# A vision tower's q/k features in three blocks of 128, and its expert stage with three weight sets and a resident bias table

## The chip, the cores and the metric

The kernel runs on one core of a Trainium2 chip. Its engines work side by side: TensorE (PE) multiplies, VectorE (DVE), ScalarE (ACT) and GpSimd (POOL) do the elementwise work, SyncE (SP) issues most DMAs. The metric is device time in microseconds (us) of one execution; the number given for a kernel is the median of its runs.

## The reference

A tower of three parts over 16 images of 3x64x64 pixels, 256 tokens an image, 192 features a token, all in f32:

```
h = tokens(x)                                   # 3 patch sizes along a Hilbert curve, fused to 192 features
q, k, v = split(layernorm(h) @ w_qkv)           # 12 heads of 16
a = softmax(q @ k.T / 4) @ v                    # per image and head, 256 x 256 scores
h = h + layernorm(a @ w_out + b_out) * g + b
xn = layernorm(h)
probs = softmax(xn @ Wr.T)                      # 16 experts, the best 2 of each token
y = sum over the token's 2 experts e of probs[e] * (gelu(xn @ W1[e] + b1[e]) @ W2[e] + b2[e])   # 192 -> 768 -> 192
out = h + (xn + y)
```

## The kernel before

The program is written engine by engine: each engine has its own list of work in a fixed order, and semaphores tie the lists together. After the tokeniser (to about 93 us of the span) a loop of 16 steps runs the attention, one image a step. Within a step the work of three images is interleaved: attention of image i, the q/k/v features of image i+1, and the closing layers of image i-1.

**q and k.** Scores are computed in bf16 with both operands split into three parts (a high, a middle and a low part), so that the sum of six products keeps f32 precision. `f_qk` on PE (L802 to L809) makes the features of q, then later those of k, as two halves of 96 rows side by side, 96x512, in the PSUM bank M0. ACT copies them to bf16 (the high part, L1032; for q with the scale 1/4), DVE subtracts it (L1180), ACT makes the middle part (L1038), POOL the low one (L1327). The three parts lie feature-major on 96 partitions; scores need them head-major, 16 feature rows times part on partitions and 12 heads on the free axis. So SP stores them into the DRAM array `qk_d` ("qk_parts", `st_qk`, L658) and loads them back rearranged (`ld_qk`): for q three DMAs of 3, 2 and 1 parts (L671), for k six DMAs of one part each (L666). Three further rows of the q operand carry the negated row maximum, loaded by `a_mx` (L650) from `nmT` for each half of the heads. SP's list within a step is: max rows of the first half, q store, q loads, k store, max rows of the second half, k loads. The scores (`a_s`, L828) of a step's four groups of three heads give the maxima (DVE L1188); `a_st` (L849) computes the scores again, transposed, with the maximum subtracted by those three rows; then come exponentials (ACT L1055) and the product with v (L860).

**Experts.** After the routing, the token rows are sorted by expert into 79 tiles of 128 rows; a tile holds rows of one expert. POOL gathers a tile's rows from DRAM (`x2_rows`) with an indirect DMA. PE transposes them (`rows_T`, L390, 96 features in each of two halves), multiplies with W1 (`up`, L401 and L402: 6 blocks of 128 features, each from two matmuls, over 96 rows and over 97, where the 97th row is the bias against a row of ones), and with W2 (`down`, L412). ACT applies GELU to 128x768 at once (L439), DVE adds the second bias (L563), POOL scatters the rows to DRAM. PE's order is up(t+1), rows_T(t+2), down(t). SP loads the weights of tile t into one of two buffer sets by t mod 2 (`moe_loads`, L330 to L342), and skips the load when tile t-2 had the same expert. The loops over tiles are hardware loops of four tiles a turn. A tail gathers each token's two rows and adds them.

PSUM is one tile `BK` of 8 banks, which is why most rows of PE name it; most SBUF buffers are cut from one allocation and are called `shared`.

Of the kernel before, what the change touches and what calls it, by code (L numbers as in the profile page):

```python
# [15 lines left out]
def vit_tower(nc, x0, x1, x2, w0t, w1t, w2t, b012, wft, bf, idx0, idx1, idx2, w_qkv, w_out, b_out, ln_g, ln_b,  # L16
# [24 lines left out]
    X0, X1, X2 = GP * C0, GP * C1, GP * C2  # L41
    NX1, NX2 = X1 // KH, X2 // P
# [12 lines left out]
    x2_d = nc.dram_tensor("x2_rows", ((NT + 1) * P, E), fp32).ap()  # L55
# [6 lines left out]
    qk_d = nc.dram_tensor("qk_parts", (2, 2, NPART, E, T), bf16).ap()  # L62
# [4 lines left out]
    with ctx:  # L67
# [47 lines left out]
        def carve(memory, size):  # L115
# [3 lines left out]
            def part(shape, dt=fp32):  # L119
# [11 lines left out]
                if len(shape) == 2:  # L131
# [22 lines left out]
        qk = early([KH, 2, NPART, 2, T], bf16)  # L154
        qkr = [early([KH, 2 * T]) for which in range(2)]
# [15 lines left out]
        w2f = sb("w2f", [P, NX2, E])  # L171
# [22 lines left out]
        padrow = sb("padrow", [P, E])  # L194
# [40 lines left out]
        w1b = [late([KH + 1, 2, FF]) for p in range(2)]  # L235
        w2b = [late([P, FC, E]) for p in range(2)]
        b2b = [late([P, E]) for p in range(2)]
        NB = 4
        xt = [late([P, E]) for b in range(NB)]
# [4 lines left out]
        xtT = [late([KH + 1, 2, P]) for p in range(2)]  # L244
        hT = [late([P, FF]) for p in range(2)]
# [6 lines left out]
        H = [BK[:, 2 * p:2 * p + 2, :].rearrange("p b n -> p (b n)")[:, 0:FF] for p in range(2)]  # L252
# [10 lines left out]
                 "m_x0 m_x1 m_x2 m_x3 m_wa0 m_wa1 m_wb0 m_wb1 m_b0 m_b1 m_tr m_xT m_s1 m_gelu m_s2 m_y "  # L263
                 "m_sc0 m_sc1 m_sc2 m_sc3 ld_p0 ld_p1 ld_p2 ld_p3 ld_p4 ld_p5 ld_p6 ld_p7 c_first c_out "
                 "out_done").split()
# [46 lines left out]
        def tile_at(k, n):  # L312

            return k + n // 4, n % 4

        def moe_loads(sp):
            sp.wait_ge(s["r_tab"], 1)
            def expert(t):
                return sp.value_load(tab[0:1, ds(t, 1)], min_val=0, max_val=NE - 1)  # L319

            def fresh(t):

                if isinstance(t, int) and t < 2:
                    return None
                return sp.value_load(r_new[0:1, ds(t, 1)], min_val=0, max_val=1)  # L325

            def first(t, p):
                e, new = expert(t), fresh(t)
                wait_prev(sp, s["m_s1"], t - 1)
                sp.dma_start(w1b[p][0:KH, :, :], ew1[ds(e, 1), :, :].rearrange("a (c p) f -> p (a c) f", p=KH),  # L330
                             cond=new) \
                    .then_inc(s[f"m_wa{p}"], 16)
                sp.dma_start(w1b[p][KH:KH + 1, 1, :], eb1[ds(e, 1), :], cond=new).then_inc(s[f"m_wa{p}"], 16)

            def second(t, p):
                e, new = expert(t), fresh(t)
                wait_prev(sp, s["m_s2"], t - 1)
                sp.dma_start(w2b[p][:, :, :], ew2[ds(e, 1), :, :].rearrange("a (c p) d -> p (a c) d", p=P),
                             cond=new) \
                    .then_inc(s[f"m_wb{p}"], 16)  # L340
                wait_prev(sp, s["m_y"], t - 1)
                sp.dma_start(b2b[p][:, :], eb2[ds(e, 1), :].rearrange("a d -> (a d)").partition_broadcast(P),  # L342
                             cond=new) \
                    .then_inc(s[f"m_b{p}"], 16)


            first(0, 0)
            for t in range(2):
                first(t + 1, (t + 1) % 2)
                second(t, t % 2)  # L350
            with sp.Fori(0, (NTILE - 3) // 4) as k:
                for j in range(4):
                    first(4 * k + j + 3, (j + 1) % 2)
                    second(4 * k + j + 2, j % 2)
            second(NTILE - 1, (NTILE - 1) % 2)
# [14 lines left out]
        def moe_tensor(pe):  # L370
# [5 lines left out]
            for c in range(PAIRS // CG):  # L376
                pe.wait_ge(s["oh_lo"], c + 1)
                pe.wait_ge(s["oh_id"], c + 1)
                for g in range(CG):
                    last = nc.tensor.matmul(BK[:, 0, 0:NTILE], oh_lo[c % 2][:, g, :], oh_v[c % 2][:, g, :],  # L380
                                            start=(c == 0 and g == 0), stop=(c == PAIRS // CG - 1 and g == CG - 1))
                last.then_inc(s["oh_pe"], 1)
            pe.wait_ge(s["r_meta"], 1)

            def rows_T(q, r):
                t, p = 4 * q + r, r % 2
                pe.wait_ge(s[f"m_x{r}"], 16 * q + 16)
                wait_prev(pe, s["m_xT"], t - 1)
                for c in range(2):
                    last = nc.tensor.matmul(XT[p][0:KH, c * P:(c + 1) * P], xt[r][:, c * KH:(c + 1) * KH],  # L390
                                            ident[:, :], start=True, stop=True, is_transpose=True)
                last.then_inc(s["m_tr"], 1)

            def up(q, r):
                t, p = 4 * q + r, r % 2
                pe.wait_ge(s["m_xT"], t + 1)
                pe.wait_ge(s[f"m_wa{p}"], 64 * q + 32 * (r // 2) + 32)
# [8 lines left out]
            def down(q, r):  # L406
                t, p = 4 * q + r, r % 2
                pe.wait_ge(s["m_gelu"], t + 1)
                pe.wait_ge(s[f"m_wb{p}"], 32 * q + 16 * (r // 2) + 16)
                wait_prev(pe, s["m_y"], t - 1)  # L410
                for c in range(FC):
                    last = nc.tensor.matmul(Y[p], hT[p][:, c * P:(c + 1) * P], w2b[p][:, c, :],  # L412
                                            start=(c == 0), stop=(c == FC - 1))
                last.then_inc(s["m_s2"], 1)

            rows_T(0, 0)
            rows_T(0, 1)
            up(0, 0)
            up(0, 1)
            rows_T(0, 2)  # L420
            down(0, 0)
            with pe.Fori(0, (NTILE - 3) // 4) as k:
                for j in range(4):
                    up(*tile_at(k, j + 2))
                    rows_T(*tile_at(k, j + 3))
                    down(*tile_at(k, j + 1))
            up(*tile_at(0, NTILE - 1))
            down(*tile_at(0, NTILE - 2))
            down(*tile_at(0, NTILE - 1))

        def moe_scalar(act):
# [3 lines left out]
            def gelu(q, r):  # L435
                t, p = 4 * q + r, r % 2
# [4 lines left out]
            for t in range(3):  # L441
                gelu(0, t)
            with act.Fori(0, (NTILE - 3) // 4) as k:
                for j in range(4):
                    gelu(*tile_at(k, j + 3))

        def moe_vector(dve):
# [12 lines left out]
            for p in range(2):  # L460
                V.memset(xtT[p][KH:KH + 1, :, :], 1.0)
# [20 lines left out]
            V.tensor_copy(r_pad[:, :], padid_i[:, :])  # L482
            V.tensor_copy(r_id[:, 0, :], tokid_i[:, :])
# [37 lines left out]
            for c in range(PAIRS // CG):  # L521
                b, at = c % 2, slice(c * CG, (c + 1) * CG)
                if c == 2:
# [5 lines left out]
                    V.tensor_tensor(r_new[:, 2:NTILE], r_tf[:, 2:NTILE], r_tf[:, 0:NTILE - 2], ALU.not_equal)  # L529
                    V.tensor_copy(tab[:, :], r_tf[:, :]).then_inc(s["r_tab"], 1)  # L530
                if c >= 2:
# [19 lines left out]
            def rows_T(q, r):  # L551
# [892 lines left out]
```

## Time and profile before

| | us |
|---|---|
| median of 3 runs | 991.75 (985.94 to 997.18) |
| profiled execution, its own time | 988.53 |
| its span, first to last instruction | 986.7 |
| PE busy | 812.8 (82%) |
| ACT / DVE / POOL busy | 276.9 / 389.3 / 396.8 |
| mean granted clock of PE | 0.917 of full speed |

The busy times are sums over the whole span, in which three stages differ: attention until about 490 us, experts from 566 to 952, a tail of DMA and DVE behind it. A granted clock of 1.00 is full speed (2.4 GHz), 0.50 the lower level (1.2 GHz). "f32 x2" in a row of matmuls counts passes: an f32 matmul takes two.

### The profile page before, as it was taken

The page shows a single profiled execution, that of the slowest core. Times are in us where ns is not written, and L with a number is a line of the kernel's source. Part 1 is how long each engine was busy: PE and PEld are TensorE (multiplying, and loading weights), DVE is VectorE, ACT ScalarE, POOL GpSimd, SP SyncE. Part 2 cuts the span into 40 slices and gives each one's busy share as a digit, 9 for nine tenths or more (in the row PEclk, how much of TensorE's full clock was granted, in tenths as well). Part 3 has the DMA queues.
Part 4 walks back from the last instruction along what each step waited for, and adds up shares of the span by engine and source line. Part 5 has one row for each costly group of instructions (what it writes and reads, how often), then busy time and mean ns, then how long its engine had stood idle before and what let it go on. Part 6 is the DMA issues. An engine that isn't in the chain of part 4 may idle for free.

```text
span 986.7 us, 18452 instructions
## 1 busy us (share of the span) xinstructions
PE 812.8 (82%) x5953; PEld 690.8 (70%) x5953; DVE 389.3 (39%) x818; ACT 276.9 (28%) x400; POOL 396.8 (40%) x569
## 2 busy tenths in 40 slices
PE   1675788988999999987514799999999999999960
PEld 1553556666666666664314799999999999999960
DVE  3102455666666666664279411111111111111118
ACT  0121444555555555553210011111111111111100
POOL 6731244444444444543413523444343444333310
PEclk9985999999999999998755599999999999999985
DMA  7613333333333333332021165235277556465129
GB/s 212 82 19 73 74 74 73 74 74 73 73 73 76 81 73 80 84 74 43 1 128 50 43 160 145 81 102 144 64 207 198 155 145 177 122 173 162 42 72 332
DMA packets 84201, 103.25 MB, mean 105 GB/s; under 512 B 14686, under 2 KB 69838, under 8 KB 83980
## 3 DMA queue, kind: packets, MB, share of 16 engines
q1 hardware_dynamic: 75020, 84.98, 34.1%
q0 software_dynamic: 9152, 17.90, 6.7%
q8 instruction: 15, 0.25, 0.1%
q14 instruction: 14, 0.11, 0.0%
HBM read 139.96 MB, written 25.36 MB: 168 GB/s over the span
## 4 chain that ended last, share of the span: by engine, by line
PE 39%; DVE 6%; SPq 2%; DMA 1%; issue 1%; POOL 1%; ACT 0%; DVEq 0%; POOLq 0%
PE BK L412 15%; PE BK L401 10%; PE BK L402 10%; DVE hr L581 2%; PE BK L380 2%; PE BK L390 2%; DMA shared<-eb 1%; SPq L319 0%; DMA shared<-pair_rows 0%; SPq L325 0%; DVE pixels L533 0%; DMA shared<-x_rows,shared 0%; DVE shared L492 0%; DVE shared L525 0%; DMA pair_rows<-shared 0%
## 5 line engine op out<-in xcount | busy, mean ns | idle before, releaser
L401 PE MATMUL BK<-shared 96*128 96x128 f32 x948 | 184.8, 276 | 0.4 <-DMA shared<-eb 0.4
L402 PE MATMUL BK<-shared 97*128 97x128 f32 x948 | 184.4, 276 | 0.0
L439 ACT ACTIVATE shared<-BK 128x768 f32<-128x768 f32 x79 | 64.0, 810 | 383.7 <-PE BK L402 383.7
L412 PE MATMUL BK<-shared 128*128 128x192 f32 x948 | 167.8, 325 | 0.3 <-DMA shared<-ew 0.3
L610 POOL DMA_INDIRECT pair_rows<-shared x79 | 78.0, 987 | 215.7 <-DVE shared L563 211.5
L412 PEld LDWEIGHTS BK<-shared 128*128 128x128 f32 x948 | 152.9, 189 | 0.5 <-DMA shared<-ew 0.5
L401 PEld LDWEIGHTS BK<-shared 96*128 96x128 f32 x948 | 148.5, 192 | 1.3 <-issue 1.0
L402 PEld LDWEIGHTS BK<-shared 97*128 97x128 f32 x948 | 144.8, 192 | 0.0
L1188 DVE TENSOR_REDUCE negmax<-BK 128x6 f32<-128x1536 f32 x64 | 112.2, 1753 | 24.2 <-PE BK L828 22.9
L555 DVE COPY shared<-BK 96x256 f32<-96x256 f32 x79 | 33.3, 421 | 203.3 <-PE BK L390 203.3
L1055 ACT ACTIVATE shared<-BK 128x1536 f32<-128x1536 f32 x64 | 92.5, 1446 | 22.2 <-PE BK L849 21.6
L604 POOL DMA_INDIRECT shared<-x_rows,shared x79 | 76.7, 971 | 30.2 <-issue 23.4
L860 PE MATMUL BK<-shared,v 128*32 128x256 f32 x768 | 68.5, 387 | 14.4 <-ACT oT L1061 14.4
L563 DVE TENSOR_TENSOR shared<-BK,shared 128x192 f32<-128x192 f32 x79 | 28.2, 357 | 128.4 <-PE BK L412 128.4
L808 PE MATMUL BK<-x1T,wqkv 96*96 96x256 f32 x256 | 66.5, 406 | 8.0 <-DVE shared L1180 7.3
L828 PE MATMUL BK<-shared 96*128 96x256 bf16 x384 | 55.7, 284 | 16.9 <-DMA shared<-qk_parts 13.1
L1337 POOL TENSOR_TENSOR nm<-negmax,ones 128x12 bf16<-128x12 f32 x32 | 6.7, 211 | 141.2 <-DVE negmax L1188 141.2
L828 PEld LDWEIGHTS BK<-shared 96*128 96x128 bf16 x384 | 36.1, 101 | 35.4 <-DMA shared<-qk_parts 11.7
L849 PE MATMUL BK<-shared 99*128 99x256 bf16 x384 | 53.4, 276 | 9.0 <-ACT shared L1055 9.0
L808 PEld LDWEIGHTS BK<-x1T,wqkv 96*96 96x96 f32 x256 | 41.8, 173 | 23.7 <-DVE shared L1180 10.8
L860 PEld LDWEIGHTS BK<-shared,v 128*32 128x32 f32 x768 | 25.4, 109 | 44.3 <-ACT oT L1061 22.9
L1327 POOL TENSOR_TENSOR shared<-shared 96x512 bf16<-96x512 f32 x32 | 36.8, 1152 | 34.2 <-ACT shared L1038 34.2
(166 smaller groups left out, 1023.2 us busy)
## 6 DMA issues: line engine op xcount, KB each, us to landing
shared<-ew SPq DMA_DIRECT2D x158, 576.0 KB
shared<-qk_parts SPq DMA_DIRECT2D x112, 96.0 KB, 3.3
qk_parts<-shared SPq DMA_DIRECT2D x32, 288.0 KB, 2.9
shared<-eb SPq DMA_DIRECT2D x79, 96.0 KB
shared<-qk_parts SPq DMA_DIRECT2D x16, 288.0 KB, 3.9
shared<-qk_parts SPq DMA_DIRECT2D x16, 192.0 KB, 4.2
x_rows<-xrow SPq DMA_DIRECT2D x1, 3072.0 KB, 8.7
xrow<-pair_rows SPq DMA_DIRECT2D x8, 384.0 KB, 8.3
```

The lines of the kernel that those rows point to most:

```text
L401: nc.tensor.matmul(o, w1b[p][0:KH, 0, c * P:(c + 1) * P], xtT[p][0:KH, 0, :], start=True, stop=False)
L402: last = nc.tensor.matmul(o, w1b[p][:, 1, c * P:(c + 1) * P], xtT[p][:, 1, :], start=False, stop=True)
L412: last = nc.tensor.matmul(Y[p], hT[p][:, c * P:(c + 1) * P], w2b[p][:, c, :], start=(c == 0), stop=(c == FC - 1))
L439: nc.scalar.activation(hT[p][:, :], H[p], ACT.Gelu).then_inc(s["m_gelu"], 1)
L604: nc.gpsimd.indirect_dma_start(xt[t % NB][:, :], None, x2_d, bass.IndirectOffsetOnAxis(t_src[:, t:t + 1], 0)) \
L610: nc.gpsimd.indirect_dma_start(pair_d, bass.IndirectOffsetOnAxis(t_dst[:, t:t + 1], 0), ysum[t % NB][:, :], None).then_inc(s[f"m_sc{t % NB ...
L808: last = nc.tensor.matmul(M0[0:KH, h * T:(h + 1) * T], wqkv[:, c, at:at + KH], x1T[:, c, :], start=(c == 0), stop=(c == 1))
L828: last = nc.tensor.matmul(S[:, a, t * T:(t + 1) * T], qs[p][0:KS, h, t * P:(t + 1) * P], ks[p][0:KS, h, :], start=True, stop=True)
L849: last = nc.tensor.matmul(ST[:, a, t * T:(t + 1) * T], ks[p][:, h, t * P:(t + 1) * P], qs[p][:, h, :], start=True, stop=True)
L860: last = nc.tensor.matmul(M1[32 * a:32 * a + 32, 0:T], v[p][:, t, HU * u + a, :], pT[u % 2][:, a, t * T:(t + 1) * T], start=(t == 0), stop ...
L1055: nc.scalar.activation(pT[u % 2][:, :, :], ST[:, :, :], ACT.Exp).then_inc(s["act_exp"], 1)
L1188: nc.vector.tensor_reduce(negmax[:, :, HU * u:HU * u + HU].rearrange("p t h -> p h t"), S[:, :, :].rearrange("p a (t k) -> p a t k", t=TT) ...
```

## The change

Attention: q and k together are 384 features, now three blocks of 128 rows. The first piece (STAGE 0) makes two blocks, which are all of q and a third of k; the second makes the last block. Parts lie on 128 partitions, `qk_d` holds q and k in one array of 2E rows per part, and the first piece is stored by two DMAs. The scale is multiplied into the weights once. Experts: three weight sets; W1 is split into its first 128 rows (`w1a`) and its last 64 rows, which are copied once at the start into a second DRAM array with the two halves of the features under each other on 128 rows (`w1c_d`, loaded as `w1c`). Of the matmuls over 64 rows those of the first three blocks use array rows 0 to 63, the others rows 64 to 127, in turn. Token rows are 256 wide, with the last 64 features twice. The first bias is a table `b1t` with one column for each block and tile, made once after the routing, and GELU is applied in six pieces with it. A load is skipped when tile t-3 had the same expert. The loops over tiles are written out.

```diff
+    QC = 2 * E // P
+    STAGE = (slice(0, 2), slice(2, QC))
-    qk_d = nc.dram_tensor("qk_parts", (2, 2, NPART, E, T), bf16).ap()
+    qk_d = nc.dram_tensor("qk_parts", (2, NPART, 2 * E, T), bf16).ap()
+    KR, HC = E - P, FC // 2
+    w1c_d = nc.dram_tensor("up_rest", (NE, P, FF // 2), fp32).ap()
+    NW = 3
...
+        def chosen(t):
+            e = sp.value_load(tab[0:1, t:t + 1], min_val=0, max_val=NE - 1)
+            new = None if t < NW else sp.value_load(r_new[0:1, t:t + 1], min_val=0, max_val=1)
+            return e, new
+        def first(t, e, new):
+            w = t % NW
+            wait_prev(sp, s["m_s1"], t - NW + 1)
+            sp.dma_start(w1a[w][:, :], ew1[ds(e, 1), 0:P, :].rearrange("a k f -> (a k) f"), cond=new) \
+                .then_inc(s[f"m_wa{w}"], 16)
+            sp.dma_start(w1c[w][:, :], w1c_d[ds(e, 1), :, :].rearrange("a k f -> (a k) f"), cond=new) \
+                .then_inc(s[f"m_wa{w}"], 16)
...
+            for c in range(FC):
+                last = nc.tensor.matmul(BK[:, 1, c * NTILE:(c + 1) * NTILE], b1r[:, c * P:(c + 1) * P], b1e[:, :],
+                                        start=True, stop=True)
...
                 for c in range(FC):
-                    o = H[p][:, c * P:(c + 1) * P]
-                    nc.tensor.matmul(o, w1b[p][0:KH, 0, c * P:(c + 1) * P], xtT[p][0:KH, 0, :], start=True, stop=False)
-                    last = nc.tensor.matmul(o, w1b[p][:, 1, c * P:(c + 1) * P], xtT[p][:, 1, :],
-                                            start=False, stop=True)
+                    nc.tensor.matmul(H[p][c], w1a[w][:, c * P:(c + 1) * P], xtT[p][:, 0, :],
+                                     start=(c % HC == 0), stop=False, skip_group_check=True)
+                for c in range(HC):
+                    for h in range(2):
+                        k = slice(h * KR, (h + 1) * KR)
+                        last = nc.tensor.matmul(H[p][h * HC + c], w1c[w][k, c * P:(c + 1) * P], xtT[p][k, 1, :],
+                                                start=False, stop=True, skip_group_check=True)
...
-                nc.scalar.activation(hT[p][:, :], H[p], ACT.Gelu).then_inc(s["m_gelu"], 1)
+                for c in range(FC):
+                    last = nc.scalar.activation(hT[p][:, c * P:(c + 1) * P], H[p][c], ACT.Gelu, bias=b1t[:, c, t:t + 1])
+                last.then_inc(s["m_gelu"], 1)
...
-                    V.tensor_tensor(r_new[:, 2:NTILE], r_tf[:, 2:NTILE], r_tf[:, 0:NTILE - 2], ALU.not_equal)
+                    V.tensor_tensor(r_new[:, NW:NTILE], r_tf[:, NW:NTILE], r_tf[:, 0:NTILE - NW], ALU.not_equal)
...
-                sp.dma_start(qk_d[p, which].rearrange("b (c r) t -> r b c t", r=KH), qk[:, which, :, :, :]) \
-                    .then_inc(s[f"st_qk{p}"], 16)
+                for c in range(QC)[STAGE[which]]:
+                    sp.dma_start(qk_d[p][:, c * P:(c + 1) * P, :].rearrange("b r t -> r b t"), qk[:, :, c, :]) \
+                        .then_inc(s[f"st_qk{p}"], 16)
...
             def ld_qk(p, m, which):
-                sp.wait_ge(s[f"st_qk{p}"], 32 * m + 16 * which + 16)
-                src = qk_d[p, which]
+                sp.wait_ge(s[f"st_qk{p}"], 16 * QC * m + 16 * range(QC)[STAGE[which]].stop)
+                src = qk_d[p][:, which * E:(which + 1) * E, :]
...
+            for h in range(2):
+                sp.dma_start(w1c_d[:, h * KR:(h + 1) * KR, :], ew1[:, P:E, h * (FF // 2):(h + 1) * (FF // 2)]) \
+                    .then_inc(s["st_w1c"], 16)
...
+            rows = x2_d[0:NTOK, :].rearrange("(p t) e -> p t e", t=NT)
+            sp.dma_start(rows[:, :, 0:E], xrow[:, :, :]).then_inc(s["st_x2"], 16)
+            sp.dma_start(rows[:, :, E:2 * P], xrow[:, :, P:E]).then_inc(s["st_x2"], 16)
...
-                for h in range(2):
-                    at = which * E + h * KH
-                    for c in range(2):
-                        last = nc.tensor.matmul(M0[0:KH, h * T:(h + 1) * T], wqkv[:, c, at:at + KH], x1T[:, c, :],
-                                                start=(c == 0), stop=(c == 1))
+                for c in range(QC)[STAGE[which]]:
+                    for k in range(2):
+                        last = nc.tensor.matmul(M0[:, c % 2 * T:(c % 2 + 1) * T], wqkv[:, k, c * P:(c + 1) * P],
+                                                x1T[:, k, :], start=(k == 0), stop=(k == 1))
```

The loads of q and k themselves (the `dma_start` calls behind `src`) read as they did; what changes is the array that `src` names, and with it the pattern that the DMA reads. On SP, in one step of the attention, the DMAs stood like this before ("48x3072" is 48 rows of 3072 elements; in brackets the semaphores an issue waits for):

```order
L658 DMA qk_parts<-shared 96x6x256 [waits pool_q3,ld_const]
L671 DMA shared<-qk_parts 48x3072 [waits st_qk1]
L671 DMA shared<-qk_parts 32x3072
L671 DMA shared<-qk_parts 16x3072
L658 DMA qk_parts<-shared 96x6x256 [waits pool_k3,ld_const]
L650 DMA shared<-nmT 3x6x256 [waits act_nmT]
L666 DMA shared<-qk_parts 16x3072 [waits st_qk1]
L666 DMA shared<-qk_parts 16x3072 x5
```

And in the changed kernel, in the same place on SP:

```order
L664 DMA qk_parts<-shared 128x3x256 [waits pool_q3,ld_const]
L664 DMA qk_parts<-shared 128x3x256
L677 DMA shared<-qk_parts 48x1x3072 [waits st_qk1]
L677 DMA shared<-qk_parts 32x1x3072
L677 DMA shared<-qk_parts 16x3072
L664 DMA qk_parts<-shared 128x3x256 [waits pool_k3,ld_const]
L656 DMA shared<-nmT 3x6x256 [waits act_nmT]
L672 DMA shared<-qk_parts 16x3072 [waits st_qk1]
L672 DMA shared<-qk_parts 16x3072 x5
```

The order of the steps is the same and the first piece has two stores. The loads of three and of two parts are no longer one plain list of rows: within a part the 16 rows follow one another 6 KB apart, as before, but from part to part the array jumps by 2E rows instead of E, so that the pattern read is 3 (or 2) times 16 rows.

On PE, one tile of the expert stage before:

```order
L401 MATMUL BK<-shared 128x128
L402 MATMUL BK<-shared 128x128
...
L401 MATMUL BK<-shared 128x128
L402 MATMUL BK<-shared 128x128
L390 MATMUL BK<-ident,shared 96x128 x2
L412 MATMUL BK<-shared 128x192 x6
```

And in the changed kernel:

```order
L411 MATMUL BK<-shared 128x128 x6
L416 MATMUL BK<-shared 128x128 x6
L401 MATMUL BK<-ident,shared 128x128 x2
L426 MATMUL BK<-shared,pixels 128x192 x6
```

The six matmuls over 128 rows (L411) now stand together, and the six over 64 rows (L416) behind them; transposes and the down projection follow as they did.

## Rows read from the trace of the kernel before

**Rows 1.** Stretches of the stages: length, busy us (instructions) of each engine, clock, DMA.

```profile
200.00:300.00 100.00, 90.71 (x698) 63.83 (x697) 64.11 (x129) 52.77 (x80) 46.71 (x93) 1.00 0.35 76
600.00:700.00 100.00, 100.00 (x783) 100.00 (x782) 15.93 (x42) 16.29 (x21) 39.80 (x41) 1.00 0.37 105
```

**Rows 2.** The page's groups: busy us, mean ns of one, idle before, its releaser.

```profile
L401 PE MATMUL BK<-shared 96*128 96x128 f32 x948 | 184.8, 276 | 0.4 <-DMA shared<-eb 0.4
L412 PE MATMUL BK<-shared 128*128 128x192 f32 x948 | 167.8, 325 | 0.3 <-DMA shared<-ew 0.3
L828 PE MATMUL BK<-shared 96*128 96x256 bf16 x384 | 55.7, 284 | 16.9 <-DMA shared<-qk_parts 13.1
```

**Rows 3.** PE's timeline in one expert tile: start us, length us, passes.

```profile
698.53 0.39 PE L401 MATMUL BK<-shared 96*128 96x128 f32 x2
...
701.21 0.38 PE L390 MATMUL BK<-ident,shared 128*96 128x128 f32 x2
701.43 2.12 PE L412 MATMUL BK<-shared 128*128 128x192 f32 x12
703.39 0.38 PE L401 MATMUL BK<-shared 96*128 96x128 f32 x2
```

**Rows 4.** Timeline of one attention step; in brackets idle before and its releaser.

```profile
333.72 0.83 PE L828 MATMUL BK<-shared 96*128 96x256 bf16 x6 [0.20 <-DMA shared<-qk_parts]
...
347.20 1.15 POOL L1327 TENSOR_TENSOR shared<-shared 96x512 bf16<-96x512 f32 x1
...
352.94 0.82 PE L849 MATMUL BK<-shared 99*128 99x256 bf16 x6
...
357.39 0.83 PE L828 MATMUL BK<-shared 96*128 96x256 bf16 x6 [0.27 <-DMA shared<-qk_parts]
```

**Rows 5.** SP's DMA issues in that step: k store, k loads.

```profile
348.43 0.32 SPq L658 DMA_DIRECT2D qk_parts<-shared  x1
...
351.44 2.61 SPq L666 DMA_DIRECT2D shared<-qk_parts  x6
```

**Rows 6.** PE's timeline where 32-column matmuls (L860) stand between whole-array ones.

```profile
310.89 1.06 PE L860 MATMUL BK<-shared,v 128*32 128x256 f32 x12
311.88 0.64 PE L722 MATMUL BK<-ident,xn 128*96 128x128 f32 x4
312.44 0.55 PE L722 MATMUL BK<-ident,oT 96*128 96x96 f32 x4
```

**Rows 7.** ACT's timeline: a copy of 256 columns, and the GELU of a tile.

```profile
333.92 0.37 ACT L1061 ACTIVATE oT<-BK 96x256 f32<-96x256 f32 x1
...
701.49 0.81 ACT L439 ACTIVATE shared<-BK 128x768 f32<-128x768 f32 x1 [4.13 <-PE BK L402]
```

**Rows 8.** DMA in the stretch in which the first weights arrive.

```profile
537.50:545.00 7.50, 6.33 (x30) 6.36 (x31) 7.23 (x5) 0.00 (x0) 5.39 (x3) 0.50 0.95 249
```

**Rows 9.** DMA in three stretches: nmT's load alone, the q loads, the tail.

```profile
342.50:342.65 0.15, 0.15 (x2) 0.14 (x1) 0.15 (x1) 0.00 (x0) 0.15 (x1) 1.00 0.19 51
346.60:349.70 3.10, 3.10 (x29) 2.03 (x28) 2.31 (x9) 1.77 (x4) 2.47 (x6) 1.00 0.97 199
960.00:986.70 26.70, 0.00 (x0) 0.00 (x0) 21.89 (x64) 0.00 (x0) 0.00 (x0) 0.50 0.94 335
```

**Rows 10.** SP and PE at the first image, PE at two later ones, one slow stretch.

```profile
80.99 1.24 SPq L671 DMA_DIRECT2D shared<-qk_parts  x3
...
87.02 2.62 SPq L666 DMA_DIRECT2D shared<-qk_parts  x6
...
92.80 1.46 PE L828 MATMUL BK<-shared 96*128 96x256 bf16 x6 [5.00 <-DMA shared<-qk_parts]
...
166.72 0.83 PE L828 MATMUL BK<-shared 96*128 96x256 bf16 x6 [1.82 <-DMA shared<-qk_parts]
...
168.00:171.40 3.40, 3.40 (x22) 2.31 (x17) 2.04 (x3) 0.97 (x2) 0.00 (x0) 0.50 0.00 0
...
452.76 0.83 PE L828 MATMUL BK<-shared 96*128 96x256 bf16 x6 [0.78 <-DMA shared<-qk_parts]
```

More of the change, by code:

```diff
@@ L153, in vit_tower @@
         early = carve(shared, n_shared)
-        qk = early([KH, 2, NPART, 2, T], bf16)
-        qkr = [early([KH, 2 * T]) for which in range(2)]
+        qk = early([P, NPART, QC, T], bf16)
+        qkr = early([P, QC, T])
         qs = [early([KM, HEADS, T], bf16) for p in range(2)]
@@ L170, in vit_tower @@
         x1Ts = under_qs([KH, B, NX1, T1])
-        w2f = sb("w2f", [P, NX2, E])
+        w2f = early([P, NX2, E])
         oT = sb("oT", [HU * 32, U, T])
@@ L243, in vit_tower @@
         t_dst = late([P, NTILE], i32)
-        xtT = [late([KH + 1, 2, P]) for p in range(2)]
-        hT = [late([P, FF]) for p in range(2)]
+        xtT = [late([P, 2, P]) for p in range(2)]
+        after_onehot = carve(pixels, n_pixels)
+        hT = [after_onehot([P, FF]) for p in range(2)]
         ysum = [late([P, E]) for b in range(NB)]
@@ L357, in moe_loads @@
+            before = chosen(0)
+            first(0, *before)
+            for t in range(1, NTILE):
+                now = chosen(t)
+                first(t, *now)
+                second(t - 1, *before)
+                before = now
+            second(NTILE - 1, *before)
             for b in range(NB):
@@ L428, in moe_tensor @@
-            down(*tile_at(0, NTILE - 2))
-            down(*tile_at(0, NTILE - 1))
+            rows_T(0)
+            rows_T(1)
+            up(0)
+            for t in range(1, NTILE):
+                up(t)
+                if t + 1 < NTILE:
+                    rows_T(t + 1)
+                down(t - 1)
+            down(NTILE - 1)
         def moe_scalar(act):
@@ L1025, in f_x1T, with f_qk @@
                     .then_inc(s["act_x1T"], 1)
-            def f_qk(n, p, which, scale, ready, done):
+            def f_qk(n, p, which, ready, done):
                 act.wait_ge(ready, n + 1)
                 if which == 0:
-                    wait_prev(act, s[f"st_qk{1 - p}"], 32 * half(n + 1, 1 - p))
-                nc.scalar.activation(qk[:, which, 0, :, :].rearrange("p h t -> p (h t)"), M0[0:KH, :], ACT.Copy,
-                                     scale=scale).then_inc(done, 1)
+                    wait_prev(act, s[f"st_qk{1 - p}"], 16 * QC * half(n + 1, 1 - p))
+                part = qk[:, 0, STAGE[which], :]
+                nc.scalar.activation(part, M0[:, 0:part.shape[1] * T].rearrange("p (c t) -> p c t", t=T), ACT.Copy) \
+                    .then_inc(done, 1)
             def f_qk2(n, which, ready, done):
                 act.wait_ge(ready, n + 1)
-                nc.scalar.activation(qk[:, which, 1, :, :].rearrange("p h t -> p (h t)"), qkr[which][:, :], ACT.Copy) \
-                    .then_inc(done, 1)
+                c = STAGE[which]
+                nc.scalar.activation(qk[:, 1, c, :], qkr[:, c, :], ACT.Copy).then_inc(done, 1)
             def f_v(n, p):
```

181 lines of the change are left out of this document (76 added, 105 removed).

## The prediction

> **What bounds the kernel now.** The table of stages says where TensorE is the limit: PE is busy 90.7 of every 100 us in the attention stage, all of 100 us in the expert stage, and not at all in the tail [rows 1, 9]. The page's groups say which instructions these are: in the expert stage the up projection (L401, L402) and the down projection (L412); DMA delays it there by 0.7 us in all [rows 2]. So an expert tile costs what PE spends on it. One tile runs from the L401 at 698.53 to the L401 at 703.39: 4.86 us, 2.68 of it up (24 passes, two to each of 12 matmuls, 0.112 each), 0.22 transposes, 1.96 down [rows 3]. In the attention stage the row to look at is L828, the first scores of an image: it waited 13.1 us for transfers from qk_parts [rows 2]. From 333.72 to 357.39 is one image, 23.67 us, and the L828 at its end still waits 0.27 us for the same transfer [rows 4]. So there the bound is shared: PE is nearly full, and a chain of DMAs ends just as PE wants its data. Whatever lengthens that chain lengthens the step. The chain stands in SP's issues: q store, q loads (they move from 346.6 on [rows 9]), k store 348.43, the max rows (nmT) right behind it, k loads 351.44, which waited for the k store to land [rows 5]; L828 starts 5.95 us after the first of the k loads was issued.
>
> **Expert stage.** Up keeps six matmuls over 128 rows (12 passes, 12 x 0.112 = 1.34 us). The other 64 rows are six matmuls that alternate between the upper and the lower half of the array. No row shows row halves. The nearest show parts of the array side by side: the 12 passes of L860, 256 columns by 32 wide, begin at 310.89 and L722 follows at 311.88 [rows 6]. One pass of 256 f32 columns is 0.216 us (two of the 0.112 for 128, less rounding), so 12 in a row would take 2.6; they took 0.99, four rounds of three plus 0.13. L722's four passes then take 0.56 instead of 0.45, 0.11 more, so I put 0.28 us on a tile for going into the smaller shape and back. Side by side: 1.34 + 6 x 0.112 + 0.28 = 2.29; with 0.22 and 1.96 a tile is 4.47, 0.39 less. Not side by side: 1.34 + 1.34 + 0.28 = 2.96, the tile 5.14, 0.28 more. I take the first, by L860: **-0.39 x 79 = -31**; the other end is +22.
>
> The GELU becomes six activations with the table's column as bias. ACT takes 0.37 us for 256 columns and 0.81 for 768 [rows 7], so 0.15 + 0.22 per 256: 0.26 for 128, 1.6 us for six. They lie beside the next up and transposes, 2.5 us, and ACT was idle over 4 us before each [rows 7]; only the last tile shows it (+0.5). If an activation took the whole 0.37, 2.2 us would still fit.
>
> Loads: three sets mean that an expert's first three tiles load, not its first two. From the reference's routing (3 3 9 8 8 3 1 4 1 5 5 4 6 4 4 5 tiles) that is 44 sets of 1.25 MB instead of 30. In the densest stretch, the first nine tiles, all load: with 0.2 MB of rows some 1.45 MB per 4.47 us, 324 GB/s, where the trace shows 249 [rows 8]. That is 5.8 us per tile, 1.35 short; over nine 12 us, of which three sets filled ahead take most: I take **+4** (0 to +12). The stalls for weights of before, 0.3 and 0.4 [rows 2], stay in that. SP issues five DMAs a tile instead of four, an estimate of 0.3 us each from its rows here [rows 5], inside a tile. Expert sum **-27**.
>
> **Attention, without its loads.** The k half has two matmuls instead of four, 256 columns instead of 512 for ACT, DVE and POOL. POOL's k piece at 347.20, 1.15 us, halves, and the pieces ahead of it too, so the k store is issued some 1.2 us sooner, at about 347.3. PE saves four passes of the k features, 0.216 each, 0.86 us; but as long as DMA ends last in a step, nothing of it is seen: 0 to -0.5 a step. The scale moves into the weights, once, beside the first loads: 0. Two stores replace the q store: 0.33 us more of SP ahead of the q loads.
>
> **Attention, the q loads.** This is where I expect the time to go. DRAM now holds q and k in one array, so the three parts of q aren't one run of 48 rows any more, but 3 groups of 16 with a gap: the load reads a pattern whose outer length is 3, and the second one's is 2. Before, both were one list, 48 and 32. The one DMA here with an outer length of 3, nmT, 9 KB, has the share of engines at 0.19 while it runs alone: 3 of 16 [rows 9]. If the outer length sets the number of engines, the 288 KB load goes through 3 engines and the 192 KB load through 2: 98 KB on each engine used, instead of 30 KB on all 16 for both. Per engine the rows give 12.8 GB/s (199 over 0.97 x 16, these same loads with all engines contending), 16.8 (nmT, small pieces) and 22.3 (335 over 0.94 x 16, the tail) [rows 9]. I take 22.3, as contention is gone and the pieces are 6 KB: 4.4 us per load. If both start at the same engine, 8.8 us on two engines. They land not at about 349.7 but at 346.9 + 8.8 = 355.7.
>
> Alone this would be harmless: q is wanted at 357.4. But the k store and then the max rows stand behind them in the same queue, on all engines, those two included. The k store, issued at 347.3, has to push its own 12 KB through (0.6 us): landed about 356.3 instead of 351.4. The k loads wait for it, and S(0) comes 5.95 after: 362.3 instead of 357.4. The max rows land about 356.5, so L849 at 352.94 [rows 4] starts 3.5 us late, and the 4.45 us of PE work from there to L828 ends at 361; so DMA stays last. Some 4.9 us on a 23.67 us step; measured against the mean of 24.0 (452.76 less 92.80 over 15 [rows 4, 10]) it is 4.5: 15 x 4.5 = 68, and +4.5 for the first image, where q loads at 80.99 and the k loads at 87.02 stand in the same chain [rows 10]. The clock adds a little: after a gap of 1.82 us before L828 at 166.72, a stretch of 3.4 us had 0.50, the lower of the two levels [rows 10]; the new gaps are longer, but the work slowed has slack until the DMA: +2 (0 to +12). **Attention +74.** Bounds: both loads on separate engines, 4.4 us, land at 351.3, and nothing is late: -7 to 0. At 12.8 GB/s: 15.4 us, +6.6 more a step, +180.
>
> The Trainium skill, "DMA: Bandwidth & Descriptors", section "Why a DMA increments its semaphore by 16 and not by 1", says that a DMA uses the largest number up to 16 that divides the slowest dimension of both patterns, and on this kind of queue the lowest-numbered engines. By it the loads share engines, the sum above; nmT's 3 of 16 agrees with the first half, and no row here shows which engines.
>
> **The rest.** Copying the lower rows of W1 in DRAM, two DMAs of 1.5 MB, is issued by SP among the tokeniser's loads; 3 MB read and 3 MB written at 249 GB/s [rows 8] are 25 us at most, and the queue's first q loads are at 80.99 [rows 10], so 0 (0 to +3, if the last gathers suffer). Six bias matmuls and a copy stand before the first tile, whose rows and weights are still arriving: 0. One compare and one copy in the routing, and a second store of rows: +0.5 (0 to +1).
>
> **Sum.** Against the profiled run's own 988.53 us (0.3% under the median 991.75): 988.5 - 27 + 74 + 0.5 = **1036**.
>
> **The rivals.** (1) *Faster: the loads don't narrow, or lie on separate engines.* The place is the k store's landing; the point is whether the q loads end before the k store wants their engines, about 351. For it: nmT has three rows at its destination, the q loads have 48, and if the destination alone counts they spread as before. Against it: the three parts of q stand outermost on the side that is read. Then the time is 988.5 - 27 - 4 = 957. Chance 0.18. (2) *The halves don't run side by side*, everything else as forecast: tile 5.14, +53 against the sum, 1089. For it: L860's shapes split columns, not rows. Chance 0.09. (3) *They overlap in part.* With half the gain lost, 6 x 0.056 = 0.34 us a tile, +26: 1062. Chance 0.12. The Trainium skill's page "TensorE: Matmul & The Clock Gate", section "Measured speedup vs the span model", gives 3.07 where four row groups run together; by that share two halves would gain 1.54, the 12 passes 0.87 instead of 0.67 us, and the time be about 1052, an estimate; L860's four full rounds speak against it, and row groups no row here shows. (4) *Loads narrow but quick, or the step absorbs half*: with +35 in attention 997, within 1%. Chance 0.07. (5) *The third set costs more than it covers*: with 44 loads instead of 30, PE waits the full 1.35 us in some 25 fresh tiles, +34 instead of +4, and the time is 1066. For it: 1.45 MB a tile is more than DMA moved [rows 8]; against it: 44 sets are 55 MB in the 350 us of the stage, 157 GB/s, and most of them lie early. Chance 0.05.
>
> **Numbers.** The forecast itself, narrow loads on shared engines and halves side by side, has 0.49: its own range 1014 to 1082, from engines a sixth quicker than 22.3 GB/s (1.4 us less on 16 images) to 16.8 (2.9 us more). Slower by over 1%, which is about what a measurement here can tell from no change: 0.49 + 0.09 + 0.12 + 0.05 = 0.75. Within: 0.07. Faster: 0.18. The range leaves out the fast case and the slowest rate: 985 to 1095.
>
> **What would show it.** After: the share of engines during the q loads near 0.15 to 0.3 for 8 to 9 us; L828 waiting for qk_parts about 1.5 us an image and L849 about 3 for nmT; images 28.5 us apart. In the expert stage tiles of 4.47 us, 2.3 of it up; six activations of 0.26; weight waits only in the first ten tiles and where short experts follow one another. It is wrong if the q loads land within 5 us at a share near 1: then the kernel is faster by what the expert stage gives.

## The result, and the profile after

The changed kernel takes 1099.81 us, median of 10 runs (1094.52 to 1108.40), against 989.99 of the kernel before: a ratio of 1.112 (1.108 to 1.116). It is 110 us slower, where 46 were forecast, and lies just above the range of 985 to 1095. The profiled execution has a span of 1099.4 us, 112.7 more than before.

By stages, from the starts of single rows: the first image's scores begin at 100.52 instead of 92.80 (+7.7, rows 10); the sixteenth image's at 583.31 instead of 452.76, which is 32.2 us an image instead of 24.0 (+122.8); from there to the first down projection +8.5, 7.5 of them in the last image; from the first to the last down projection 349.4 us instead of 376.0 (-26.6); the tail +0.2. So the expert stage gave what it was to give, and the attention lost 138 us.

Two rows of PE's timeline of the changed kernel (start us, length us; in brackets the idle time before and its releaser) mark the first and the sixteenth image:

```profile
100.52 0.82 PE L838 MATMUL BK<-shared 96*128 96x256 bf16 x3 [14.02 <-DMA shared<-qk_parts]
...
583.31 0.82 PE L838 MATMUL BK<-shared 96*128 96x256 bf16 x3
```

**Attention.** PE's waits in the changed kernel (us in total, times, longest):

```profile
PE BK L859 <- DMA shared<-nmT: 91.2, 15, 8.2
...
PE BK L838 <- DMA shared<-qk_parts: 14.0, 1, 14.0
```

L859 (L849 before) needs the max rows, a load of 9 KB. It waited 91.2 us for them, 6 us in each of 15 images; before, PE never waited for nmT. The first scores, which had waited 13.1 us for the q and k loads [rows 2], wait only in the first image. One image of the changed kernel, in the timeline of SP and PE:

```profile
391.74 1.46 PE L838 MATMUL BK<-shared 96*128 96x256 bf16 x6
...
401.65 0.92 SPq L664 DMA_DIRECT2D qk_parts<-shared  x2
...
404.43 1.90 SPq L677 DMA_DIRECT2D shared<-qk_parts  x3
...
406.43 0.37 SPq L664 DMA_DIRECT2D qk_parts<-shared  x1
...
407.07 0.78 SPq L656 DMA_DIRECT2D shared<-nmT  x1
...
417.06 2.63 SPq L672 DMA_DIRECT2D shared<-qk_parts  x6
417.26 1.46 PE L859 MATMUL BK<-shared 99*128 99x256 bf16 x6 [5.61 <-DMA shared<-nmT]
...
423.52 0.98 PE L838 MATMUL BK<-shared 96*128 96x256 bf16 x6
```

Read it beside rows 4 and 5. The k store is issued at 406.43, 2.0 us after the q loads; its landing releases the k loads, and these are issued only at 417.06. From the k store's issue to that it took 3.0 us before (348.43 to 351.44) and 10.6 now. The max rows, issued at 407.07, arrive only after that as well. What moved in the meantime is in these stretches of the changed kernel (length, busy us of PE, PEld, DVE, ACT, POOL, granted clock, share of the 16 DMA engines, GB/s):

```profile
405.90:416.10 10.20, 4.90 (x45) 2.75 (x43) 2.52 (x9) 3.70 (x7) 5.34 (x7) 0.88 0.25 77
409.00:413.50 4.50, 2.35 (x20) 1.46 (x20) 0.56 (x1) 1.23 (x3) 3.91 (x5) 1.00 0.19 62
413.75:423.50 9.75, 6.21 (x32) 3.88 (x32) 2.54 (x11) 2.90 (x2) 1.75 (x5) 0.50 0.34 72
140.00:480.00 340.00, 252.94 (x1708) 169.15 (x1707) 157.89 (x324) 128.98 (x203) 116.15 (x235) 0.85 0.22 56
```

In the middle of the q loads the engines are busy at a share of 0.19, three of 16, where the same 576 KB had 0.97 before [rows 9]. The third row is the second effect: after the idle 5.6 us PE runs at 0.50, the lower level, for almost 10 us, over the end of this image and into the next; the L838 at 391.74 above, with its 1.46 us instead of 0.83 [rows 4], is the same thing one image earlier.

**Experts.** One tile of the changed kernel on PE (start, length, passes):

```profile
805.77 1.50 PE L411 MATMUL BK<-shared 128*128 128x128 f32 x12
807.20 0.94 PE L416 MATMUL BK<-shared 64*128 64x128 f32 x12
808.07 0.44 PE L401 MATMUL BK<-ident,shared 128*128 128x128 f32 x2
808.35 2.12 PE L426 MATMUL BK<-shared,pixels 128*128 128x192 f32 x12
810.32 1.50 PE L411 MATMUL BK<-shared 128*128 128x128 f32 x12
```

From start to start: 1.43 us for the matmuls over 128 rows, 0.87 for those over 64, 0.28 for the transposes, 1.97 for down, together 4.55 against 4.86 [rows 3]. The 12 passes over half of the array take 0.87 us, where 12 over the whole take 1.34 (12 x 0.112). ACT's six activations take 1.66 us behind 2.88 of waiting, so they are covered:

```profile
808.19 1.66 ACT L450 ACTIVATE pixels<-BK,b1t 128x128 f32<-128x128 f32 x6 [2.88 <-PE BK L416]
```

### The profile page after: what moved, and what is told of

The parts are those of the page before. It is cut to its first block and busy times, and to the rows that moved or that the text cites. A ratio compares the mean times of both kernels' runs of the same rounds, so it can differ in the third digit from the quotient of the medians.

```text
span 1099.4 us, 17350 instructions
## 1 busy us (share of the span) xinstructions
PE 833.2 (76%) x5901; PEld 667.8 (61%) x5901; DVE 385.5 (35%) x820; ACT 339.9 (31%) x795; POOL 391.6 (36%) x570
## 5 line engine op out<-in xcount | busy, mean ns | idle before, releaser
L450 ACT ACTIVATE pixels<-BK,b1t 128x128 f32<-128x128 f32 x474 | 131.0, 376 | 221.9 <-PE BK L416 221.9
L426 PE MATMUL BK<-shared,pixels 128*128 128x192 f32 x948 | 168.0, 325 | 0.0
L426 PEld LDWEIGHTS BK<-shared,pixels 128*128 128x128 f32 x948 | 153.0, 189 | 0.3 <-ACT pixels L450 0.2
L859 PE MATMUL BK<-shared 99*128 99x256 bf16 x384 | 74.5, 349 | 94.7 <-DMA shared<-nmT 91.2
L411 PE MATMUL BK<-shared 128*128 128x128 f32 x948 | 120.2, 277 | 0.0
L411 PEld LDWEIGHTS BK<-shared 128*128 128x128 f32 x948 | 117.4, 194 | 0.2 <-issue 0.2
L859 PEld LDWEIGHTS BK<-shared 99*128 99x128 bf16 x384 | 41.6, 119 | 113.4 <-DMA shared<-nmT 95.4
L565 DVE COPY shared<-BK 128x256 f32<-128x256 f32 x79 | 33.5, 425 | 178.6 <-PE BK L401 178.6
L838 PE MATMUL BK<-shared 96*128 96x256 bf16 x384 | 61.2, 303 | 25.5 <-DMA shared<-qk_parts 14.0
L416 PE MATMUL BK<-shared 64*128 64x128 f32 x948 | 74.8, 290 | 0.0
L838 PEld LDWEIGHTS BK<-shared 96*128 96x128 bf16 x384 | 37.3, 107 | 53.8 <-DMA shared<-qk_parts 18.6
L416 PEld LDWEIGHTS BK<-shared 64*128 64x128 f32 x948 | 59.6, 189 | 9.6 <-issue 0.2
L818 PE MATMUL BK<-x1T,wqkv 96*128 96x256 f32 x192 | 53.3, 417 | 8.3 <-DVE shared L1194 7.7
```

The source lines that it names most:

```text
L411: nc.tensor.matmul(H[p][c], w1a[w][:, c * P:(c + 1) * P], xtT[p][:, 0, :], start=(c % HC == 0), stop=False, skip_group_check=True)
L416: last = nc.tensor.matmul(H[p][h * HC + c], w1c[w][k, c * P:(c + 1) * P], xtT[p][k, 1, :], start=False, stop=True, skip_group_check=True)
L450: last = nc.scalar.activation(hT[p][:, c * P:(c + 1) * P], H[p][c], ACT.Gelu, bias=b1t[:, c, t:t + 1])
L818: last = nc.tensor.matmul(M0[:, c % 2 * T:(c % 2 + 1) * T], wqkv[:, k, c * P:(c + 1) * P], x1T[:, k, :], start=(k == 0), stop=(k == 1))
L838: last = nc.tensor.matmul(S[:, a, t * T:(t + 1) * T], qs[p][0:KS, h, t * P:(t + 1) * P], ks[p][0:KS, h, :], start=True, stop=True)
L859: last = nc.tensor.matmul(ST[:, a, t * T:(t + 1) * T], ks[p][:, h, t * P:(t + 1) * P], qs[p][:, h, :], start=True, stop=True)
```

## The experiments

Theory A was the forecast's: q's parts, no longer one run in DRAM, are loaded through 3 and 2 engines, and the k store and the max rows stand behind them in the queues of these engines. Its rivals: the blocks of 128 themselves cost the time; the narrow loads lie on separate engines; the clock.

**q and k apart again.** Blocks of 128 and the expert stage as changed; the DRAM array is the old one, and for it the parts are stored by four DMAs an image instead of three.

```diff
-    qk_d = nc.dram_tensor("qk_parts", (2, NPART, 2 * E, T), bf16).ap()
+    qk_d = nc.dram_tensor("qk_parts", (2, 2, NPART, E, T), bf16).ap()
...
-                for c in range(QC)[STAGE[which]]:
-                    sp.dma_start(qk_d[p][:, c * P:(c + 1) * P, :].rearrange("b r t -> r b t"), qk[:, :, c, :]) \
+                r = 2 * P - E
+                pieces = ((slice(0, r), qk[r:P, :, 1, :]), (slice(r, E), qk[:, :, 2, :])) if which else \
+                    ((slice(0, P), qk[:, :, 0, :]), (slice(P, E), qk[0:E - P, :, 1, :]))
+                for to, part in pieces:
+                    sp.dma_start(qk_d[p, which][:, to, :].rearrange("b r t -> r b t"), part) \
```

> The changed kernel with q and k apart again in DRAM, so that the three parts of q are one run of rows; blocks of 128 and the expert stage as changed, four stores an image instead of three. Theory A (the q loads go through 3 and 2 engines, and the k store and the max rows stand behind them there): images 23.5 to 24.2 us apart instead of 32, the 91 us of waiting for nmT below 3, the expert stage as in the changed kernel (349 us), time 955 to 968. Rival B (blocks of 128 features and their two stores themselves are what costs): images stay at 31 or more, time 1085 to 1105.

Measured: 965.44 us, 0.976 of the kernel before (0.973 to 0.979). Images come 23.9 us apart, the wait for nmT is down to 0.5 us, and that of the first scores is about what it was:

```profile
PE BK L841 <- DMA shared<-qk_parts: 12.0, 10, 6.7
```

Theory A by its numbers; rival B falls. All that the changed kernel loses, and more, is in how the array lies in DRAM.

**The kernel before, with gaps.** The other direction: a gap behind each part, and for it each store as two of 96 rows.

```diff
-    qk_d = nc.dram_tensor("qk_parts", (2, 2, NPART, E, T), bf16).ap()
+    qk_d = nc.dram_tensor("qk_parts", (2, 2, NPART, 2 * E, T), bf16).ap()
...
-                sp.dma_start(qk_d[p, which].rearrange("b (c r) t -> r b c t", r=KH), qk[:, which, :, :, :]) \
+                for c in range(2):
+                    sp.dma_start(qk_d[p, which][:, c * KH:(c + 1) * KH, :].rearrange("b r t -> r b t"),
+                                 qk[:, which, :, c, :]).then_inc(s[f"st_qk{p}"], 16)
...
-                src = qk_d[p, which]
+                src = qk_d[p, which][:, 0:E, :]
```

> The kernel before with nothing changed but a gap in DRAM behind each part of q and of k (and each store as two of 96 rows, since one can't skip the gap). Theory A: the loads narrow here too: images 31 to 33 us apart, some 90 us of waiting for nmT, time 1115 to 1135 (988 and the 138 us that the attention gained in the changed kernel, 10 less or more). Rival B: nothing but the second store is seen, time 988 to 1000.

Measured: 1115.69 us, images 32.0 us apart, and the row that was not there before:

```profile
PE BK L850 <- DMA shared<-nmT: 88.4, 15, 6.9
```

So a gap costs some 125 us, with not a byte more to move. The split stores aren't the cause: the first run has four stores an image as well, and its images are 23.9 us apart.

**Only the load of two parts made wide.**

```diff
-        N_QK = 16 * (NPART + len(KPART))
+        N_QK = 16 * (NPART + 1 + len(KPART))
...
-                for nq in range(NPART, 0, -1):
+                for lo, hi in ((0, 3), (0, 1), (1, 2), (0, 1)):
+                    nq = hi - lo
                     sp.dma_start(qs[p][at * HD:(at + nq) * HD, :, :],
-                                 src[0:nq].rearrange("b (d h) t -> b d h t", d=HD)).then_inc(s[f"ld_qk{p}"], 16)
+                                 src[lo:hi].rearrange("b (d h) t -> b d h t", d=HD)).then_inc(s[f"ld_qk{p}"], 16)
```

> The changed kernel with the load of two parts as two loads of one part, which read 16 plain rows each; the load of three parts as changed. Theory A (both narrow loads begin at the same engines and follow each other there): the q loads end some 3.8 us sooner, the k store and the max rows too, images 26.5 to 28.5 us apart, time 1015 to 1045. Rival C (they lie on separate engines, and the longer load alone sets the landing): images as before this edit, 31 to 32.5, time 1085 to 1105.

Measured: 1051.75 us, images 29.2 us apart, a miss of both, but by very different amounts: 7 above A's range, 33 below C's.

```profile
PE BK L860 <- DMA shared<-nmT: 49.1, 15, 5.0
```

The wait fell by almost half. With the two loads on separate engines the longer one would have set the landing, and nothing would have moved; so they do stand behind each other on the same engines. The saving is 3.0 us an image and not 3.8: from the issue of the q loads to that of the k loads it takes 9.7 us (371.16 to 380.88), where the changed kernel takes 12.6.

**All matmuls over 64 rows on the same half** (first run's kernel; three of the six blocks of hidden features then get other numbers).

```diff
-                        k = slice(h * KR, (h + 1) * KR)
+                        k = slice(0, KR)
```

> The kernel of the first run, with all matmuls over 64 rows on array rows 0 to 63 (so the second half of these weights isn't used; the outputs of three feature blocks are other numbers). Theory A (the two halves of the array work side by side): 12 passes of 0.112 take 1.34 us instead of 0.87, a tile 5.0 to 5.2 us instead of 4.54, time 35 to 50 above the first run. Rival D (the halves don't overlap, and the gain on a tile came from elsewhere): tile 4.5 to 4.6, time within 5 of the first run.

Measured: 1016.69 us, the tile 5.20. PE's timeline of one tile:

```profile
700.00 1.60 PE L416 MATMUL BK<-shared 64*128 64x128 f32 x12
701.53 0.44 PE L401 MATMUL BK<-ident,shared 128*128 128x128 f32 x2
```

The 12 passes take 1.53 us instead of 0.87. The difference, 0.66, is six passes of 0.112: in the changed kernel the two halves overlap in full, and about 0.2 in either number is the change of shape.

**PE kept busy in the wait.** The changed kernel with idle work, to part the clock from the DMA.

```diff
+    WARM = 50
...
+                if u == 2:
+                    pe.wait_ge(s["dve_max"], U * i + U)
+                    for r in range(WARM):
+                        nc.tensor.matmul(S[:, 0, 0:T], qs[p][0:KS, 0, 0:P], ks[p][0:KS, 0, :], start=True, stop=True)
```

> The changed kernel, with 50 further matmuls of 256 columns, whose results nobody reads, on PE right ahead of the wait for the max rows in each image (5.4 us at full clock). Theory A with the clock as its second part (the idle 5.6 us lower the granted clock to 0.50 for some 10 us, across the end of one image and the beginning of the next): the clock stays at 1.00 through the images, they come 29.5 to 30.8 us apart instead of 32, time 1070 to 1090, although PE has more to do. Rival E (the lower clock lies beside the DMA's wait and costs nothing): images 31.5 or more, time 1095 to 1110.

Measured: 1078.38 us, images 30.8 us apart. The stretch of 340 us that has a mean clock of 0.85 in the changed kernel has 0.98 here, and PE is busy 40 us longer:

```profile
140.00:480.00 340.00, 293.52 (x2337) 214.93 (x2336) 166.64 (x344) 134.08 (x212) 119.67 (x245) 0.98 0.23 58
```

More work for PE, 21 us less time, in a single run, but below every one of the changed kernel's (1094.52 and more): about that much of the loss is the clock's, and the DMA's wait did not cover it. PE now waits little for nmT (5.1 us in all), and the first scores wait for qk_parts in 14 images, not in one:

```profile
PE BK L839 <- DMA shared<-qk_parts: 30.2, 14, 14.0
```

**The q loads last.** The changed kernel; q loads behind the k store and the max rows (and, with one semaphore for all stores, after the k store's landing).

```diff
-                sp.wait_ge(s[f"st_qk{p}"], 16 * QC * m + 16 * range(QC)[STAGE[which]].stop)
+                sp.wait_ge(s[f"st_qk{p}"], 16 * QC * m + 16 * QC)
...
                     st_qk(n, q, 0)
-                    ld_qk(q, m, 0)
                     st_qk(n, q, 1)
                 if att:
                     a_mx(i, p, 1)
                 if tb:
+                    ld_qk(q, m, 0)
                     ld_qk(q, m, 1)
```

> The changed kernel with the q loads issued behind the k store and the max rows of the second half (they then wait for the k store to have landed). Theory A (the wait for nmT is only a place in the queue behind the narrow loads): the 91 us of waiting for nmT fall below 8, and waits of 2 to 6 us an image for qk_parts at the first scores take their place; images 28.5 to 31 us apart, time 1045 to 1090. Rival F (the max rows are late for a reason of their own): 70 us or more of waiting for nmT stay, time above 1095.

Measured: 1123.81 us. PE no longer waits for nmT, and in its place stands:

```profile
PE BK L838 <- DMA shared<-qk_parts: 143.6, 16, 13.1
```

The place in the queue is A's; rival F falls. The price isn't: images are 34.0 us apart, not 28.5 to 31. From the first q load's issue (422.79) to the next first scores (438.8) it takes 16 us. A's account, narrow loads of 10 us and then the k loads' rows, gives about 13.5; what the rest is stays open.

**The same order with wide loads.** The edit is that of the run before, on the first run's kernel.

> The kernel of the first run (q and k apart in DRAM) with the same order on SP: q loads behind the k store and the max rows. If the k store's place behind the q loads still costs something with wide loads (the 12 us of waiting for qk_parts), images come 0.2 to 0.6 us closer, time 955 to 962. If PE alone sets the step, 962 to 968. If the q loads, later now, end last, 968 to 985.

Measured: 992.83 us, 1.002 of the kernel before (0.998 to 1.006): worse than every case, though on the side of the third. Images are 25.8 us apart, and the first scores wait 33.0 us in 16 images. So the old order, q loads ahead of the k store, is worth 1.9 us an image with wide loads. It isn't what makes narrow ones dear: narrow loads cost 134 us in the old order (1099.81 against 965.44) and 131 with the q loads last (1123.81 against 992.83).

**The expert stage alone.** The kernel before with the changed expert stage and its own q and k.

```diff
-        qk = early([P, NPART, QC, T], bf16)
-        qkr = early([P, QC, T])
+        qk = early([KH, 2, NPART, 2, T], bf16)
+        qkr = [early([KH, 2 * T]) for which in range(2)]
...
+                sp.dma_start(qk_d[p, which].rearrange("b (c r) t -> r b c t", r=KH), qk[:, which, :, :, :]) \
```

> The kernel before with the changed expert stage alone (three weight sets, row halves, resident bias, rows of 256); its q and k features, stores and loads as before. Theory A (the blocks of 128 themselves are worth next to nothing, as a DMA chain and PE's other work set the step): within 4 us of the first run, 960 to 969. Rival G (they save the 0.9 us of PE and the 1.2 us on the k chain per image, and something else in the first run gave that back): 972 to 985.

Measured: 961.52 us, 0.972 (0.966 to 0.979), the fastest median of all. Images are 23.9 us apart, as in the first run: the blocks of 128, even with a good layout, buy nothing that can be measured.

**Two weight sets.** The same kernel.

```diff
-    NW = 3
+    NW = 2
```

> The kernel with the changed expert stage alone, with two weight sets instead of three (a load is skipped again when tile t-2 had the same expert). Theory A (the third set only hides loads): with a tile of 4.54 us and 1.25 MB a set the stalls of the kernel before come back and grow: 3 to 10 us above the three sets, in the first ten tiles and at two or three later places. Rival H (two sets are enough, the expert stage's gain is the tile's alone): within 2 us of three sets.

Measured: 964.65 us, 0.975 (0.971 to 0.978). The median is 3.1 us above that of three sets, which by time alone is theory A's (3 to 10) and not H's (2), but the intervals of the two ratios overlap. The traces decide: from the first down projection to the last it is 349.4 us with two sets (572.78 to 922.18) and with three (574.46 to 923.86), no tile is longer than 4.64, and PE waits for no weights in either. Rival H holds: the third set hides nothing. The few long tiles of the kernel before (5.1 to 5.6 us) are gone with two sets as well, so the third set is not what removed them; perhaps it is the row of the bias that is no longer loaded by itself, which wasn't tried.

**The halves in turn, or three and three.** On the expert stage alone.

```diff
-                for c in range(HC):
-                    for h in range(2):
+                for h in range(2):
+                    for c in range(HC):
```

> The kernel with the changed expert stage alone, with the six matmuls over 64 rows ordered three on the lower half of the array, then three on the upper, instead of in turn. Theory A (only neighbours in PE's list run side by side): at the one place where the half changes two can overlap, a tile 5.05 to 5.25 us instead of 4.54, time 40 to 56 above. Rival I (PE looks further ahead than its next matmul): tile below 4.8.

Measured: 990.30 us, the tile 4.86, between the two. PE's timeline of one tile:

```profile
701.76 1.26 PE L416 MATMUL BK<-shared 64*128 64x128 f32 x12
702.96 0.44 PE L401 MATMUL BK<-ident,shared 128*128 128x128 f32 x2
```

1.20 us, against 0.87 in turn and 1.53 on one half: half of the overlap is lost. More than one neighbour overlaps at the seam, but not three; how far PE starts ahead is left open. The order alone decides whether the expert stage gains anything: with three and three the kernel is where it was before.

## Why the prediction was right or wrong

**What bounds the kernel, and where the loss would be:** right as to the chain. That of rows 4 and 5 was the one that lengthened; narrow loads on shared engines, the k store and the max rows behind them, and L859 late were all seen, and the runs with and without gaps show the cause. What ends last was missed: DMA was to stay last, with the first scores waiting some 1.5 us an image for qk_parts, and from the second image on they don't wait for it. The Trainium skill's page "DMA: Bandwidth & Descriptors", section "Why a DMA increments its semaphore by 16 and not by 1", has the number of engines follow the slowest dimension of both patterns, on the lowest-numbered ones. The trace agrees with the number, 0.19 in the middle of the q loads, and the run in which only the load of three parts is narrow shows that the two share engines; that they are the lowest-numbered no run here shows.

**The size of that term: wrong, and this is the step that failed first.** 8.8 us were put on the q loads, from 22.3 GB/s per engine, a rate of the tail. They took 10.2 us, from 405.9 to 416.1. Over all that moved in that stretch, the k store included, an engine at work had 77/(0.25 x 16) = 19.3 GB/s, between the nearest rows of three engines alone (16.8) and that of the tail; 98 KB twice in 10.2 us gives the same. They also began to move 1.5 us after their first issue, not 1.2. The kernel before issued its q store and q loads here:

```profile
342.97 0.33 SPq L658 DMA_DIRECT2D qk_parts<-shared  x1
...
345.73 1.23 SPq L671 DMA_DIRECT2D shared<-qk_parts  x3
```

From the q loads' issue to the k loads' it is 12.6 us (404.43 to 417.06) instead of 5.7 (345.73 to 351.44), +6.9, where +4.9 was worked out. That is 2.0 on 16 images, 32 us in all. The sum then took 4.5 for the 4.9, as the images before were 24.0 us long in the mean and not 23.67; the changed ones too are longer in the mean (32.2) than the one shown (31.8), and that is 6 us more.

**The clock: too small by ten times, the second step that failed.** It was given +2 (0 to +12), on the ground that the slowed work had slack until the DMA. It had not. From the first scores, S(0) in the prediction, to the q store, which begins the chain, there is work of PE, ACT, DVE and POOL: 9.9 us (391.74 to 401.65) instead of 9.3 (333.72 to 342.97). At the image's end PE, at 0.50, takes 6.3 us from the late L859 to the next first scores (417.26 to 423.52), where the sum had 4.45; DMA's share is down to 0.01 from 421.5 on, so PE ends last and not the k loads. From the k loads' issue to the first scores that makes 6.5 instead of 5.95. With PE kept busy that stretch is 5.96 (403.18 to 409.14), DMA ends last as forecast, and 21 us come back. The last image, which issues no loads, is 7.5 us longer too, at a mean clock of 0.57 instead of 0.75; that the clock is why is argued, not tested by itself. Loads and clock, 2.0 and 1.2 us, and the 4.9 forecast make 8.1, which is what the image shown is longer than the 23.67 of rows 4.

**The expert stage:** the sum of -27 was met (-26.6), but by two misses that cancel. The tile fell by 0.32, not 0.39, as going into the smaller shape and back costs about 0.35 instead of 0.28 (0.09 before L416, 0.20 within it, 0.06 at the transposes): 5 us. The weights cost 0 instead of +4, and the old stalls of 1.7 went. The third set was to take most of a shortfall of 12 us, and with two sets none is seen. GELU was right: 1.66 us for 1.6, hidden.

**The halves side by side:** right. The 12 passes take 0.87 us from start to start, of which 0.20 is the change of shape, and that is there on one half too (1.53 for 1.34). What the second half saves is 0.66 us, six passes in full; from 1.53 to 0.87 the gain is 1.76. The Trainium skill's page "TensorE: Matmul & The Clock Gate", section "Measured speedup vs the span model", has 3.07 for four row groups, so that two might gain 1.54, an estimate by which the 12 passes take 0.87 us. The trace has that 0.87, but by luck: the passes gain more than the estimate, and the change of shape takes it back.

**The rivals:** the fast one, put at 957, is what the layout run made of it, 965: its mechanism is right, its condition, engines that don't narrow, was not met. **The rest** (copies at the start, the table, a second store of rows) was put at +0.5; the routing became 1.1 us longer.

## What to carry to other kernels

When a buffer in DRAM is laid out anew, look at the pattern that each DMA reads and writes from outside in: an outermost length of 3 or 2 leaves most engines idle, and what stands behind it in the queue waits with it, be it as small as the 9 KB of max rows, which came 10 us after their issue. Issuing such transfers ahead of the narrow loads did not help here (1123.81 us), as the narrow loads then end last. A wait of several us on PE can cost twice, since the clock that fell in it slowed the work that starts the next round. Price a transfer on few engines from both nearest rows, not from the fast one alone: 10.2 us lay about midway between the 8.8 by the tail and the 11.7 by the three engines of nmT. Where matmuls fill half of the array, let the halves alternate in the program.

## What the runs showed of the hardware

A gap in DRAM that moves not one byte more, with the stores split for it, slowed a kernel by 125 us of 990. Matmuls over 64 rows of the array, in f32, overlap in full when they alternate between halves (0.87 us for 12 passes), half when they come three and three (1.20), not at all on one half (1.53). A kernel with 40 us more of PE work in a stretch of 340 ran 21 us faster, with a mean granted clock there of 0.98 instead of 0.85.
